# A decoder kernel: four one-hot products on column strips together, key rows by transposing

## The chip, the cores and the metric

The kernel runs on one core of a Trainium2 chip. The metric is the device time of the core in microseconds, the median of several executions. Besides these, one execution was recorded by the hardware profiler; all durations below come from that one.

## What is computed

The program is a decoder of two layers on x of 2 x 512 x 128 in float32 (batch 2, sequence 512, width 128, 16 heads of 8). Each layer adds an attention, a cross attention to 77 context rows and a feed-forward part, each on a layer norm of x. Two parts matter here.

Layer 0's attention lets only the 31 queries per head that score highest on a sample attend (u is 31 here); every other position gets the mean of V:

```python
_, top_idx = jax.lax.top_k(M, u)
Q_reduce = jnp.take_along_axis(Q, top_idx[..., None], axis=2)
attn_scores = jnp.einsum('bhud,bhsd->bhus', Q_reduce, K) / scale
attn_probs = jax.nn.softmax(attn_scores, axis=-1)
context = jnp.einsum('bhus,bhsd->bhud', attn_probs, V)
out = jnp.broadcast_to(V_mean, (batch, H, seq_len, HD))
out = out.at[b_idx, h_idx, top_idx].set(context)
```

Layer 1's attention is a linear recurrence with a decay per head, computed by chunks. Keys, values and receptances are projections of x mixed with its neighbour in time:

```python
xk = x + xx * time_maa_k
k = (xk @ w_k.T).reshape(Bs, Ts, H, N).transpose(0, 2, 3, 1)
y = rr @ kk * Wmat @ vv + rr @ state * wb
state = ws * state + kk * wk @ vv
```

## The kernel before

The program is written by hand for each engine: five instruction streams (TensorE, ScalarE, VectorE, GpSimd and SyncE for the DMAs) that run in the order in which they stand and meet only at semaphores (`wait_ge`, `then_inc`). Nothing reorders them. PSUM is one tile `ps` of 8 banks of 128 x 512 floats. B = 2 batches, CB = 4 blocks of 128 positions in each, G = 4 groups of 4 heads.

**Selected attention.** The indices of the selected queries are turned into rows `diag`, spread by TensorE (L473) into banks 0 and 1, and compared on VectorE with the position: `OH` (L1393), eight one-hot blocks of 128 positions x 512 slots, four per batch. TensorE fetches the selected queries of batch b as products of `Qh` and `Ql` (high and low part) with `OH` (L479 and L480, eight products into bank 2 + b). VectorE adds the bias and masks them by head into `Qbd` (L1404, semaphore `qbd`). A second one-hot, `OHT[:, n, :]` (`place(n)`, L1398), puts a group's 128 slots on 512 positions.

The loop over n runs over the 8 pairs of batch and group, and TensorE works in it at several depths: scores of n (L495, bank n % 2), the four turnings of the probabilities of n - 1 (L503), the values of n - 2 (L513, eight small matmul records into 32 columns), and for n - 3 the product that places the group's result `dg` at its positions:

```python
i = mm(ps[32 * g:32 * g + 32, 6 + b, :], dg[:, m, :], OHT[:, m, :], start=True, stop=True)
```

This is L521. It has 128 rows and 32 columns and writes partitions 32g to 32g + 31 of bank 6 + b. VectorE's stream in iteration n: maximum of the scores (L1410), its scaling `nb` (L1411), `place(n + 4)` while n < 4, then for n - 2 the reciprocal (L1422) and the two steps that make `dg` (L1425, L1427). ScalarE: exp of n (L1131), with a read-out of its sum, then the copy of the turned probabilities of n - 1 (L1138), and after n = 6 the copy of bank 6, `attended(0)` (L1124). `a_output(0)` (L486), the output projection of batch 0, stands at n = 8 on TensorE. VectorE adds it to x and takes the statistics of the next layer norm (L1322, L1305 to L1310) in its iteration n = 8, ahead of the last two `dg`. `attended(1)` and `a_output(1)` follow the last L521.

**Recurrence.** TensorE projects, for each batch, the receptances (bank 4), the keys with channels on the partitions (`r_project_k`, L670 and L671, bank 5 or 7), and, in `r_project_rows`, the keys and the values with positions on the partitions (`mixed_rows`, L677 and L678: for each block of 128 positions one product with the present row and one with the row before, both 128 x 128). ScalarE spreads the receptances by head (`rbd`, L1206), copies the keys to `KTr` (L1211, semaphore `r_kt`) and the values to `V_tm` (L1215, `r_vt`). VectorE multiplies the key rows by the decay into `Ktm` (L1609, `r_kv`) and the receptances into `Rw` (L1603). Then for each chunk c of 128 positions: scores (L817, four row strips), VectorE's product with the decay table (L1654), the state product (L826, `Ktm` with `V_tm`), VectorE's masking and adding of the state (L1665 to L1671), and the outputs (L833, L841, on column strips). `r_project_rows(0)` stands between the scores of c = 0 and the turning of batch 1's normalised rows (`turn_batch(3, 1, 7)`, L331), which waits for the copied values, since it uses their bank. `r_project_rows(1)` stands behind the outputs of chunk 0 and ahead of the state product of chunk 1.

`keep_warm` (L325) is a product of constants into a bank that is free. In the profile a float32 matmul is two records, a turning (transpose) is one.

Of the kernel before, what the change touches and what calls it, by code (L numbers as in the profile page):

```python
# [5 lines left out]
ALU = mybir.AluOpType  # L6
# [8 lines left out]
P = 128  # L15
D = 128
B, S = 2, 512
T = B * S
NT = T // P
CB = S // P  # L20
# [4 lines left out]
G = H // 4  # L25
# [28 lines left out]
def build(nc, x, sidx, consts, small, selx, bdx, cols, rows, wa, wb, ctxt, wm, rw, wr, tdrow, urow, w1, w2, rwf, ebias, out):  # L54
    with ExitStack() as ctx:
# [5 lines left out]
        def s(name):  # L61
            if name not in made:
                made[name] = ctx.enter_context(nc.semaphore(name))
            return made[name]

        ps = ctx.enter_context(nc.psum_tensor("ps", [P, 8, 512], F32))
# [3 lines left out]
        ident, ones, inv_s = cst[:, 0:P], cst[:, P:2 * P], cst[:, 2 * P:3 * P]  # L70
# [4 lines left out]
        iota_pc = sm[:, 16:20]  # L75
# [242 lines left out]
        def _(pe):  # L318
# [154 lines left out]
                mm(ps[:, b, :], ones_r[:, :], diag[b], start=True, stop=True).then_inc(s("ib_ps"), 1)  # L473
            keep_warm(6, 5)
            pe.wait_ge(s("vm"), B)
            for b in range(B):
                pe.wait_ge(s("oh"), b + 1)
                for c in range(CB):
                    mm(ps[:, 2 + b, :], Qh[:, b, c * P:(c + 1) * P], OH[:, CB * b + c, :], start=(c == 0), stop=False)  # L479
                    i = mm(ps[:, 2 + b, :], Ql[:, b, c * P:(c + 1) * P], OH[:, CB * b + c, :], start=False, stop=(c == CB - 1))  # L480
                i.then_inc(s("qs_ps"), 1)
# [8 lines left out]
            for n in range(NG + 3):  # L490
                if n < NG:
                    b, g = n // G, n % G
                    pe.wait_ge(s("qbd"), b + 1)
                    pe.wait_ge(s("a_exp"), n - 1) if n >= 2 else pe.wait_ge(s("oh"), B)
                    mm(ps[:, n % 2, :], Qbd[:, b, 4 * g:4 * g + 4, :].rearrange("p h n -> p (h n)"), KT[:, b, :],  # L495
                       start=True, stop=True).then_inc(s("ag_ps"), 1)
                m = n - 1
                if 0 <= m < NG:
                    b, g = m // G, m % G
                    pe.wait_ge(s("a_exp"), m + 1)  # L500
                    pe.wait_ge(s("pta"), m - 1) if m >= 2 else pe.wait_ge(s("qbd"), B)
                    for c in range(CB):
                        i = tr(ps[:, 2 + m % 2, c * P:(c + 1) * P], Pa[:, m % 2, c * P:(c + 1) * P], ident)  # L503
                    i.then_inc(s("pta_ps"), 1)
                if n == NG:
                    a_output(0)
                m = n - 2
                if 0 <= m < NG:
                    b, g = m // G, m % G
                    pe.wait_ge(s("pta"), m + 1)  # L510
                    pe.wait_ge(s("dg"), m - 1) if m >= 2 else pe.wait_ge(s("qbd"), B)
                    for c in range(CB):
                        i = mm(ps[:, 4 + m % 2, 0:32], PTa[:, m % 2, c * P:(c + 1) * P],  # L513
                               V_tm[:, CB * b + c, 32 * g:32 * g + 32], start=(c == 0), stop=(c == CB - 1))
                    i.then_inc(s("pva_ps"), 1)
                m = n - 3
                if m >= 0:
                    b, g = m // G, m % G
                    pe.wait_ge(s("dg"), m + 1)
                    pe.wait_ge(s("oht"), m + 1)  # L520
                    i = mm(ps[32 * g:32 * g + 32, 6 + b, :], dg[:, m, :], OHT[:, m, :], start=True, stop=True)  # L521
                    if g == G - 1:
                        i.then_inc(s("ao_ps"), 1)

            def context(l, k, pairs):
# [146 lines left out]
            def mixed_rows(bank, b, i):  # L673

                for j in range(CB):
                    o = ps[:, bank, j * P:(j + 1) * P]
                    mm(o, now(b, j), wmix[:, i, 0, :], start=True, stop=False)  # L677
                    r = mm(o, before(b, j), wmix[:, i, 1, :], start=False, stop=True)  # L678
                return r
# [13 lines left out]
            def r_project_rows(b):  # L693

                if b:
                    pe.wait_ge(s("rbd"), 4)
                    pe.wait_ge(s("r_kv"), 3)
                mixed_rows((6, 4)[b], b, 1).then_inc(s("r_pj_ps"), 1)
                if b:
                    pe.wait_ge(s("r_kt"), 2)  # L700
                else:
                    pe.wait_ge(s("x_up"), 3 * NT)
                mixed_rows(7, b, 2).then_inc(s("r_pj_ps"), 1)

# [586 lines left out]
        def _(dve):  # L1291
# [95 lines left out]
            for j in range(4):  # L1387
                i = V.tensor_copy(idxcol[32 * j:32 * j + 32, :], idxT[:, j::4])
            link(i)
            for b in range(B):  # L1390
                dve.wait_ge(s("ib_ps"), b + 1)
                for c in range(CB):
                    i = V.tensor_scalar(OH[:, CB * b + c, :], ps[:, b, :], iota_pc[:, c:c + 1], None, ALU.is_equal)  # L1393
                i.then_inc(s("oh"), 1)

            def place(n):

                V.tensor_scalar(OHT[:, n, :], iota_row, idxcol[:, n:n + 1], None, ALU.is_equal).then_inc(s("oht"), 1)  # L1398

            for b in range(B):  # L1400
                place(2 * b)
                place(2 * b + 1)
                dve.wait_ge(s("qs_ps"), b + 1)
                V.scalar_tensor_tensor(out=Qbd[:, b, :, :], in0=ps[:, 2 + b, :].rearrange("p (h n) -> p h n", h=H),  # L1404
                                       scalar=col("a_bq"), in1=hmask.unsqueeze(2).broadcast_to([P, H, SLOTS]),
                                       op0=ALU.add, op1=ALU.mult).then_inc(s("qbd"), 1)
            for n in range(B * G + 2):
                if n < B * G:
                    dve.wait_ge(s("ag_ps"), n + 1)
                    link(V.tensor_reduce(nmx[:, n:n + 1], ps[:, n % 2, :], AXX, ALU.max))  # L1410
                    V.tensor_scalar(nb[:, n:n + 1], nmx[:, n:n + 1], -ASCALE, None, ALU.mult).then_inc(s("nb"), 1)  # L1411
                if n < B * G - 4:
                    place(n + 4)
                if n == B * G:
                    dve.wait_ge(s("xb"), 1)
                    add_residual(6, 0, "x_up", "a_op_ps")
                    ln_stats(1, 0)
                m = n - 2
                if m >= 0:
                    b, g = m // G, m % G  # L1420
                    dve.wait_ge(s("a_exp"), m + 1)
                    link(V.reciprocal(rinv[:, m:m + 1], rsum[:, m:m + 1]))  # L1422
                    dve.wait_ge(s("pva_ps"), m + 1)
                    dve.wait_ge(s("vm"), B)
                    link(V.scalar_tensor_tensor(out=dgt[:, m, :], in0=ps[:, 4 + m % 2, 0:32], scalar=rinv[:, m:m + 1],  # L1425
                                                in1=Vmb[:, b, 32 * g:32 * g + 32], op0=ALU.mult, op1=ALU.subtract))
                    V.tensor_tensor(dg[:, m, :], dgt[:, m, :], slotmask, ALU.mult).then_inc(s("dg"), 1)  # L1427
# [570 lines left out]
```

## Time and profile before

| | us |
|---|---|
| median of 3 runs | 394.54 |
| lowest, highest | 393.71, 395.9 |
| the profiled execution | 397.59 |
| its span (first to last instruction) | 395.8 |
| TensorE matmul busy | 353.0 |
| VectorE busy | 266.5 |
| ScalarE busy | 144.6 |
| GpSimd busy | 63.0 |

Times in rows are microseconds from the start of the span. PE is TensorE, PEld its weight loads, DVE VectorE, ACT ScalarE, POOL GpSimd. A row of the timeline has the start, the duration, engine, line, operation, output and inputs, shape, and the number of instructions; in brackets is the time for which the engine was idle before, and what released it. The last of a run of matmuls has a modelled end, so a row of several is longer than the time until the next can start. In the chain of waits each piece lasts until the next one begins. The clock line gives TensorE's granted clock in 40 equal slices of 9.9 us, in tenths of full speed (9 is 90% or more).

### The profile page before, as it was taken

Reading aid. Unit: us, or ns where it says so; the run is one execution under the profiler, and the core shown is the slowest. Engines: PE = TensorE matmul, PEld = TensorE weight load, DVE = VectorE, ACT = ScalarE, POOL = GpSimd, SP = SyncE. Lnnn points to the kernel's source line nnn. Section 1 sums busy time; section 2 is a strip of 40 time slices with the busy share of each in tenths; the row PEclk is TensorE's granted clock in tenths of the full one; section 3 lists DMA queues with packets and bytes.
Section 4 is the critical chain, followed back from the end, with each engine's and each line's share of the span. In section 5 each row is a group of like instructions: output and inputs, shape, how many; then the busy total and the mean of one; then the engine's idle time right before and its main releaser. Section 6 shows DMA issues by size and latency. Waiting matters only on the chain.

```text
span 395.8 us, 5601 instructions
## 1 busy us (share of the span) xinstructions
PE 353.0 (89%) x2102; PEld 209.9 (53%) x2102; DVE 266.5 (67%) x693; ACT 144.6 (37%) x285; POOL 63.0 (16%) x72
## 2 busy tenths in 40 slices
PE   8967787998999899799999988999788999998990
PEld 3655555945564353345448765655434434546690
DVE  5356998698457554866985654786855447977855
ACT  0665671303331556125420133014124450267450
POOL 3402838000003100110000110000121001432301
PEclk9986997559999999979999999999999999899996
DMA  7600000000000000000000020000000000000010
GB/s 269 240 2 2 1 0 2 0 0 0 2 0 29 0 2 1 2 0 0 1 2 2 0 107 2 2 2 2 0 2 0 2 0 2 0 0 3 0 28 26
DMA packets 5070, 7.25 MB, mean 18 GB/s; under 512 B 1331, under 2 KB 3891, under 8 KB 4915
## 3 DMA queue, kind: packets, MB, share of 16 engines
q1 hardware_dynamic: 5043, 6.89, 5.1%
q8 instruction: 17, 0.28, 0.3%
q14 instruction: 10, 0.08, 0.1%
HBM read 6.36 MB, written 0.52 MB: 17 GB/s over the span
## 4 chain that ended last, share of the span: by engine, by line
PE 61%; DVE 22%; issue 7%; ACT 6%; POOL 2%; DMA 1%; POOLq 0%; DVEq 0%; ACTq 0%
DVE Mx L1360 5%; PE ps L725 4%; PE ps L574 4%; PE ps L727 4%; PE ps L750 3%; PE ps L555 3%; PE ps L587 2%; PE ps L817 2%; ACT bd L1053 2%; PE ps L591 2%; PE ps L430 2%; PE ps L929 2%; PE ps L841 2%; PE ps L495 2%; PE ps L521 2%
## 5 line engine op out<-in xcount | busy, mean ns | idle before, releaser
L1833 POOL TENSOR_TENSOR rstd<-veps,half 128x4 f32<-128x4 f32 x14 | 14.3, 1023 | 237.4 <-DVE veps L1310 223.0
L1360 DVE TENSOR_REDUCE Mx<-ps 128x4 f32<-128x1024 f32 x32 | 36.9, 1215 | 9.2 <-PE ps L430 9.2
L325 PE MATMUL ps<-half 128*128 128x512 bf16 (+1 forms) x138 | 40.5, 424 | 1.1 <-POOL xnT L1867 1.1
L1438 DVE TENSOR_REDUCE mxp<-ps 128x8 f32<-128x616 f32 x32 | 24.6, 797 | 15.5 <-PE ps L555 15.0
L430 PE MATMUL ps<-bd,Qp 128*128 128x512 f32 x64 | 23.6, 475 | 4.6 <-ACT Qp L1058 3.3
L325 PEld LDWEIGHTS ps<-half 128*128 128x128 bf16 x138 | 14.9, 113 | 23.6 <-issue 15.2
L574 PE MATMUL ps<-Qh_f,Kbd 32*103 32x512 f32 x96 | 22.3, 623 | 1.1 <-ACT mneg L1153 0.8
L1018 ACT ACTIVATE xnT<-ps 128x512 f32<-128x512 f32 x8 | 4.8, 599 | 50.0 <-PE ps L331 50.0
L555 PE MATMUL ps<-Kbd,Qh_f 32*128 32x308 f32 x128 | 22.2, 456 | 0.6 <-DVE mxp L1438 0.5
L1654 DVE TENSOR_TENSOR big<-ps,Wtab 128x512 f32<-128x512 f32 x32 | 19.8, 682 | 2.0 <-PE ps L817 2.0
L725 PE MATMUL ps<-xnT,wm_sb 128*128 128x512 f32 x36 | 20.3, 648 | 0.8 <-ACT xnT L1018 0.8
L1167 ACT ACTIVATE aux<-ps 103x512 f32<-103x512 f32 x32 | 16.8, 599 | 9.1 <-PE ps L575 9.1
L727 PE MATMUL ps<-xnT,wm_sb 128*128 128x512 f32 x36 | 19.3, 617 | 0.0
L430 PEld LDWEIGHTS ps<-bd,Qp 128*128 128x128 f32 x64 | 12.9, 225 | 9.3 <-issue 5.4
L575 PE MATMUL ps<-mneg,indT 32*103 32x512 f32 x48 | 17.5, 791 | 0.0
L929 PE MATMUL ps<-wm_sb,xnT 128*128 128x512 f32 x32 | 15.8, 625 | 0.1
L1316 DVE TENSOR_SCALAR xn_tm<-x_tm,mv,rstd 128x128 f32<-128x128 f32 x48 | 14.6, 368 | 1.9 <-POOL rstd L1833 1.6
L555 PEld LDWEIGHTS ps<-Kbd,Qh_f 32*128 32x128 f32 x128 | 10.0, 183 | 8.1 <-DVE mxp L1438 4.9
L1273 ACT ACTIVATE big<-ps,colsb 128x512 f32<-128x512 f32 x16 | 11.6, 774 | 6.6 <-PE ps L945 6.4
L1131 ACT ACTIVATE aux<-ps,nb 128x512 f32<-128x512 f32 x8 | 5.5, 688 | 22.7 <-DVE nb L1411 22.7
L1053 ACT ACTIVATE bd<-ps,sm 128x256 fp32r<-128x256 f32 x32 | 12.1, 490 | 4.0 <-PE ps L405 4.0
L1305 DVE BATCH_NORM_STATS2 st<-x_tm 128x6 f32<-128x128 f32 x48 | 10.5, 281 | 3.8 <-DMA x_tm<-x_dram 3.4
(333 smaller groups left out, 748.0 us busy)
## 6 DMA issues: line engine op xcount, KB each, us to landing
wm_sb<-wm_dram SPq DMA_DIRECT2D x1, 1728.0 KB, 7.4
wm_sb<-w_dram SPq DMA_DIRECT2D x2, 512.0 KB, 4.1
cst<-consts_dram SPq DMA_DIRECT2D x1, 640.0 KB, 3.9
x_tm<-x_dram SPq DMA_DIRECT2D x2, 256.0 KB, 3.4
rowsb<-rows_dram SPq DMA_DIRECT2D x1, 512.0 KB, 5.5
wb_sb<-wb_dram SPq DMA_DIRECT2D x1, 512.0 KB
out_dram<-aux SPq DMA_DIRECT2D x2, 256.0 KB, 2.3
wr_sb<-wr_dram SPq DMA_DIRECT2D x1, 320.0 KB, 6.8
```

The source lines that it names most:

```text
L325: mm(ps[:, bank, 0:cols], const16[:, 0:P], const16[:, 0:cols], start=True, stop=True)
L430: i = mm(ps[:, pair + v, :], Qp[:, g, b * S + j * P:b * S + (j + 1) * P], bda[:, m % 4, 2 * v:2 * v + 2, :], start=True, stop=True)
L555: mm(ps[:, bank + v, 0:4 * NC], QTx[rows, b, j * P:(j + 1) * P], Kbd[rows, l, b, 0:4 * NC], start=True, stop=True).then_inc(s("x_s_ps"), 1)
L574: mm(ps[0:CW, g, :], Kbd[rows, l, b, cols], QTx[rows, b, :], start=True, stop=False)
L575: mm(ps[0:CW, g, :], indT[rows, cols], mneg[rows, b, :], start=False, stop=True).then_inc(s("x_st_ps"), 1)
L725: mm(ps[:, g, :], wm_sb[:, i * P:(i + 1) * P], xnT[:, b, 1:S + 1], start=True, stop=True).then_inc(s("g_ps"), 1)
L727: mm(ps[:, u, :], wm_sb[:, (NM + i) * P:(NM + i + 1) * P], xnT[:, b, 1:S + 1], start=True, stop=True).then_inc(s("u_ps"), 1)
L929: i = mm(ps[:, HB[c % 3] + v, :], xnchunk(c), w1_sb[:, v * 512:(v + 1) * 512], start=True, stop=True)
L1053: i = A(bda[:, u % 4, j, :], ps[:, 7, v * NS:(v + 1) * NS], ACT.Copy, scale=quad[:, j:j + 1])
L1360: V.tensor_reduce(Mx[:, j, b, 4 * g:4 * g + 4], ps[:, pair:pair + 2, :].rearrange("p v (h n) -> p (v h) n", n=NS), AXX, ALU.max).then_inc( ...
L1438: V.tensor_reduce(mxp[:, b, j, 64 * u:64 * u + 64:HD].rearrange("p (v h) -> p v h", v=2), ps[:, bank:bank + 2, 0:4 * NC].rearrange("p v (h ...
L1654: V.tensor_tensor(Pr[:, m % 2, 4 * q:4 * q + 4, :], ps[:, q, :].rearrange("p (h t) -> p h t", h=4), Wtab[:, 4 * q:4 * q + 4, :], ALU.mult) ...
```

## The change

Three things are edited. (1) On TensorE the eight placing products no longer stand one in each iteration n = 3 to 10; the four of a batch stand together at n = 6 and n = 10, on the four column strips of one bank, with one wait for all their inputs. (2) The order of the prologue is new: TensorE fetches the selected queries of batch 0, takes the scores of n = 0, and only then fetches those of batch 1. VectorE makes the query blocks of batch 0 between the seventh and the eighth one-hot block, those of batch 1 after the maximum of n = 0, and `place(n)` stands in iteration n for all eight. (3) In `r_project_rows` the key rows are no longer products of x with the mixed weights: the keys already projected and copied (`KTr`) are transposed, four transposes per batch, and the wait for `r_kt` stands in front of them.

```diff
--- before.py
+++ after.py
@@ -473,7 +473,9 @@
                 mm(ps[:, b, :], ones_r[:, :], diag[b], start=True, stop=True).then_inc(s("ib_ps"), 1)
             keep_warm(6, 5)
             pe.wait_ge(s("vm"), B)
-            for b in range(B):
+
+            def selected_queries(b):
+
                 pe.wait_ge(s("oh"), b + 1)
                 for c in range(CB):
                     mm(ps[:, 2 + b, :], Qh[:, b, c * P:(c + 1) * P], OH[:, CB * b + c, :], start=(c == 0), stop=False)
@@ -490,15 +492,19 @@
             for n in range(NG + 3):
                 if n < NG:
                     b, g = n // G, n % G
+                    if n == 0:
+                        selected_queries(0)
                     pe.wait_ge(s("qbd"), b + 1)
-                    pe.wait_ge(s("a_exp"), n - 1) if n >= 2 else pe.wait_ge(s("oh"), B)
+                    pe.wait_ge(s("a_exp"), n - 1) if n >= 2 else pe.wait_ge(s("oh"), n + 1)
                     mm(ps[:, n % 2, :], Qbd[:, b, 4 * g:4 * g + 4, :].rearrange("p h n -> p (h n)"), KT[:, b, :],
                        start=True, stop=True).then_inc(s("ag_ps"), 1)
+                if n == 0:
+                    selected_queries(1)
                 m = n - 1
                 if 0 <= m < NG:
                     b, g = m // G, m % G
                     pe.wait_ge(s("a_exp"), m + 1)
-                    pe.wait_ge(s("pta"), m - 1) if m >= 2 else pe.wait_ge(s("qbd"), B)
+                    pe.wait_ge(s("pta"), m - 1) if m >= 2 else pe.wait_ge(s("qbd"), m + 1)
                     for c in range(CB):
                         i = tr(ps[:, 2 + m % 2, c * P:(c + 1) * P], Pa[:, m % 2, c * P:(c + 1) * P], ident)
                     i.then_inc(s("pta_ps"), 1)
@@ -513,14 +519,14 @@
                         i = mm(ps[:, 4 + m % 2, 0:32], PTa[:, m % 2, c * P:(c + 1) * P],
                                V_tm[:, CB * b + c, 32 * g:32 * g + 32], start=(c == 0), stop=(c == CB - 1))
                     i.then_inc(s("pva_ps"), 1)
-                m = n - 3
-                if m >= 0:
-                    b, g = m // G, m % G
-                    pe.wait_ge(s("dg"), m + 1)
-                    pe.wait_ge(s("oht"), m + 1)
-                    i = mm(ps[32 * g:32 * g + 32, 6 + b, :], dg[:, m, :], OHT[:, m, :], start=True, stop=True)
-                    if g == G - 1:
-                        i.then_inc(s("ao_ps"), 1)
+                if n in (G + 2, 2 * G + 2):
+                    b = (n - 3) // G
+                    pe.wait_ge(s("dg"), G * (b + 1))
+                    pe.wait_ge(s("oht"), G * (b + 1))
+                    for g in range(G):
+                        i = mm(ps[32 * g:32 * g + 32, 6 + b, :], dg[:, G * b + g, :], OHT[:, G * b + g, :],
+                               start=True, stop=True)
+                    i.then_inc(s("ao_ps"), 1)
 
 
             def context(l, k, pairs):
@@ -695,10 +701,11 @@
                 if b:
                     pe.wait_ge(s("rbd"), 4)
                     pe.wait_ge(s("r_kv"), 3)
-                mixed_rows((6, 4)[b], b, 1).then_inc(s("r_pj_ps"), 1)
-                if b:
-                    pe.wait_ge(s("r_kt"), 2)
-                else:
+                pe.wait_ge(s("r_kt"), b + 1)
+                for j in range(CB):
+                    i = tr(ps[:, (6, 4)[b], j * P:(j + 1) * P], KTr[:, b, j * P:(j + 1) * P], ident)
+                i.then_inc(s("r_pj_ps"), 1)
+                if b == 0:
                     pe.wait_ge(s("x_up"), 3 * NT)
                 mixed_rows(7, b, 2).then_inc(s("r_pj_ps"), 1)
 
@@ -1387,30 +1394,38 @@
             for j in range(4):
                 i = V.tensor_copy(idxcol[32 * j:32 * j + 32, :], idxT[:, j::4])
             link(i)
-            for b in range(B):
+            def place(n):
+
+                V.tensor_scalar(OHT[:, n, :], iota_row, idxcol[:, n:n + 1], None, ALU.is_equal).then_inc(s("oht"), 1)
+
+            def one_hot(b, cs):
+
                 dve.wait_ge(s("ib_ps"), b + 1)
-                for c in range(CB):
+                for c in cs:
                     i = V.tensor_scalar(OH[:, CB * b + c, :], ps[:, b, :], iota_pc[:, c:c + 1], None, ALU.is_equal)
-                i.then_inc(s("oh"), 1)
-
-            def place(n):
-
-                V.tensor_scalar(OHT[:, n, :], iota_row, idxcol[:, n:n + 1], None, ALU.is_equal).then_inc(s("oht"), 1)
-
-            for b in range(B):
-                place(2 * b)
-                place(2 * b + 1)
+                if cs[-1] == CB - 1:
+                    i.then_inc(s("oh"), 1)
+
+            def query_blocks(b):
+
                 dve.wait_ge(s("qs_ps"), b + 1)
                 V.scalar_tensor_tensor(out=Qbd[:, b, :, :], in0=ps[:, 2 + b, :].rearrange("p (h n) -> p h n", h=H),
                                        scalar=col("a_bq"), in1=hmask.unsqueeze(2).broadcast_to([P, H, SLOTS]),
                                        op0=ALU.add, op1=ALU.mult).then_inc(s("qbd"), 1)
+
+            one_hot(0, range(CB))
+            one_hot(1, range(CB - 1))
+            query_blocks(0)
+            one_hot(1, range(CB - 1, CB))
             for n in range(B * G + 2):
                 if n < B * G:
                     dve.wait_ge(s("ag_ps"), n + 1)
                     link(V.tensor_reduce(nmx[:, n:n + 1], ps[:, n % 2, :], AXX, ALU.max))
                     V.tensor_scalar(nb[:, n:n + 1], nmx[:, n:n + 1], -ASCALE, None, ALU.mult).then_inc(s("nb"), 1)
-                if n < B * G - 4:
-                    place(n + 4)
+                if n < B * G:
+                    place(n)
+                if n == 0:
+                    query_blocks(1)
                 if n == B * G:
                     dve.wait_ge(s("xb"), 1)
                     add_residual(6, 0, "x_up", "a_op_ps")
```

## Rows read from the trace of the kernel before

**Rows 1.** The page of the kernel before: span, TensorE's granted clock, chain by engine.

```profile
span 395.8 us, 5601 instructions
...
PEclk9986997559999999979999999999999999899996
...
PE 61%; DVE 22%; issue 7%; ACT 6%; POOL 2%; DMA 1%; POOLq 0%; DVEq 0%; ACTq 0%
```

**Rows 2.** Chain of waits, 80 to 130 us: start us, us, what.

```profile
95.71 0.86 PE ps L495 x2
...
97.82 0.94 PE ps L495 x2
...
100.01 0.97 PE ps L521 x2
100.98 1.06 PE ps L495 x2
...
104.27 1.05 PE ps L495 x2
...
118.57 1.63 PE ps L521 x4
```

**Rows 3.** Timeline of PE, cross attention, one part: start us, us, engine, line.

```profile
149.18 1.06 PE L587 MATMUL ps<-aux,headsum 103*32 103x512 f32 x8
150.06 1.04 PE L591 MATMUL ps<-aux,Vst 103*32 103x512 f32 x8
```

**Rows 4.** Timeline, selected attention's prologue and first iterations.

```profile
84.89 5.36 DVE L1393 TENSOR_SCALAR bd<-ps,sm 128x512 fp32r<-128x512 f32 x8
...
90.30 0.50 PE L479 MATMUL ps<-bd,Qh 128*128 128x512 f32 x1 [0.20 <-DVE bd L1393]
...
90.95 0.75 DVE L1404 SCALAR_TENSOR_TENSOR aux<-ps,colsb,sm 128x512 f32<-128x512 f32 x1
...
92.25 1.88 PE L495 MATMUL ps<-KT,aux 128*128 128x512 f32 x4
...
95.40 0.69 ACT L1131 ACTIVATE aux<-ps,nb 128x512 f32<-128x512 f32 x1 [0.40 <-DVE nb L1411]
...
96.08 0.59 ACT L1138 ACTIVATE aux<-ps 128x512 f32<-128x512 f32 x1
...
97.40 0.48 DVE L1398 TENSOR_SCALAR big<-cst,idxcol 128x512 f32<-128x512 f32 x1
```

**Rows 5.** Timeline, the last iteration of the loop.

```profile
112.84 0.69 ACT L1131 ACTIVATE aux<-ps,nb 128x512 f32<-128x512 f32 x1 [1.28 <-DVE nb L1411]
...
113.42 0.19 ACT L1131 ACTIVATION_READ_ACCUMULATOR aux<-ps,nb 128x1 f32 x1
...
114.04 0.66 PE L503 MATMUL ps<-cst,aux 128*128 128x128 f32 x4
```

**Rows 6.** Chain of waits, recurrence, 220 to 300 us: start us, us, what.

```profile
232.04 0.42 PE ps L677 x2
...
235.85 0.61 ACT V_tm L1215
...
248.32 0.22 PE ps L826 x2
```

**Rows 7.** Timeline, recurrence, around the rows of K and V.

```profile
234.42 1.12 DVE L1316 TENSOR_SCALAR xn_tm<-x_tm,mv,rstd 128x128 f32<-128x128 f32 x4 [0.52 <-POOL rstd L1833]
...
236.50 0.66 PE L331 MATMUL ps<-cst,xn_tm 128*128 128x128 f32 x4 [0.69 <-ACT V_tm L1215]
...
244.51 0.46 PE L677 MATMUL ps<-wmix,xnT 128*128 128x128 f32 x2 [0.66 <-DVE aux L1603]
...
248.58 0.29 DVE L1665 TENSOR_TENSOR Um<-ps,cst 128x128 f32<-128x128 f32 x1 [1.82 <-PE ps L826]
```

**Rows 8.** Busy by stretches: us, engines busy (records), PEclk, DMA share, GB/s.

```profile
88.00:92.00 4.00, 3.79 (x15) 2.78 (x16) 4.00 (x8) 0.00 (x0) 0.00 (x0) 0.96 0.00 0
...
280.00:285.00 5.00, 2.93 (x17) 1.84 (x18) 4.83 (x16) 0.33 (x2) 1.13 (x1) 1.00 0.00 0
```

More of the change, by code:

```diff
@@ L1389, in _ @@
             link(i)
-            for b in range(B):
-                dve.wait_ge(s("ib_ps"), b + 1)
-                for c in range(CB):
-                    i = V.tensor_scalar(OH[:, CB * b + c, :], ps[:, b, :], iota_pc[:, c:c + 1], None, ALU.is_equal)
-                i.then_inc(s("oh"), 1)
             def place(n):
                 V.tensor_scalar(OHT[:, n, :], iota_row, idxcol[:, n:n + 1], None, ALU.is_equal).then_inc(s("oht"), 1)
-            for b in range(B):
-                place(2 * b)
-                place(2 * b + 1)
+            def one_hot(b, cs):
+                dve.wait_ge(s("ib_ps"), b + 1)
+                for c in cs:
+                    i = V.tensor_scalar(OH[:, CB * b + c, :], ps[:, b, :], iota_pc[:, c:c + 1], None, ALU.is_equal)
+                if cs[-1] == CB - 1:
+                    i.then_inc(s("oh"), 1)
+            def query_blocks(b):
                 dve.wait_ge(s("qs_ps"), b + 1)
```

## Prediction

> **What bounds the kernel now.** I read the page first: the span is 395.8 us, TensorE holds 61% of the chain that ended last, VectorE 22%, and the clock line shows full rate but for a few stretches [rows 1]. The profiled execution took 397.59 us, so 1.79 us lie around its span; the median of the runs shown is 394.54 us, 3.05 us less. I work out a difference in microseconds and take it from the median. A change of 0.5% (2.0 us) is about what a measurement here can tell from none.
>
> Then the chain of waits through the selected attention [rows 2]. It stays on TensorE for iteration after iteration. L495 (scores of iteration n) of n=2 begins at 95.71, of n=3 at 97.82: 2.11 us, without a product of L521. From n=3 on each iteration holds one L521: those of n=4 and n=5 begin at 100.98 and 104.27, a period of 3.29 us, of which L521 is 0.97 to 0.98. So nothing hides L521 in n=3 to n=7; an edit there shows in the end time as long as TensorE stays the last to be ready.
>
> Why is L521 dear? It uses a column strip of 32 of the array's 128, and streams 512 columns in two records (0.43 us apart, 0.98 with what the switch to strips and back adds). The cross attention has four such strip products side by side: the eight records of L587 begin at 149.18, the next eight at 150.06, so four products of 103 by 512 hold the engine for 0.88 us together, 1.06 to the last end, into one bank [rows 3].
>
> The recurrence: the rows of K and V are one run of TensorE in the chain, from 232.04 to 235.85 for batch 0 and from 244.51 to 248.32 for batch 1, 3.8 us each [rows 6, 7]. Half of its thirty-two equal records are the keys': 1.8 us, with 0.2 of the 3.8 left to start and end, 0.11 a record.
>
> **The change, part by part.** Attention, **products together.** Five L521 leave n=3 to n=7, one group of four comes back in n=6. The group is bounded by 0.88 us (strips fully beside each other) and 3.9 us (4 x 0.98, one after the other) [rows 2, 3]; I take 1.07, the length of L587's eight, which are alike in strip, columns and bank. The period without product lies between 2.11 (measured once, n=2) and 2.31 (3.29 - 0.98) [rows 2]; I take 2.15, since most of the difference is L495 that restarts after the strip. Cover: ScalarE has exp, read-out and copy, 0.69 + 0.19 + 0.59 = 1.5 [rows 4, 5]; VectorE has the maximum, its scale, the placing row, reciprocal and two dg steps, and it had all of them in n=2 too, which took 2.11. The placing one-hot (0.48, L1398) [rows 4] now stands in all eight iterations, where four had it. I cost it at nothing, behind TensorE's 2.15; were VectorE the pace, it would cost at most 4 x 0.48 = 1.9.
>
> **Prologue, reordered.** Before, VectorE made all eight one-hot parts (0.67 each, from 84.89), two placings, then the blocks of batch 0 (0.75), two placings, the blocks of batch 1 [rows 4]. The first query product ends at 90.10 (0.20 idle before 90.30). After the change VectorE has seven parts by 89.6, makes block 0 from 90.15 to 90.9, and L495 of n=0 starts at 90.95 instead of 92.25; TensorE idles 0.85 us for it. The second query product, 1.95 us long (90.30 to 92.25), follows behind L495's two records from 91.85, and L495 of n=1 starts at 93.8, ends at 94.9. VectorE makes block 1 from 94.1 to 94.9, then the maximum and its scale; in n=7 exp started 2.0 after L495 (110.85 by the period, 112.84) [rows 2, 5], so exp of n=1 starts near 95.85 instead of 95.40. ScalarE is in order: its copy of n=0, queued behind, comes at 96.7 instead of 96.08; the values product L513 waits for that, and L495 of n=3 stands behind L513. So n=3 begins 0.63 **later**, at 98.45. The early start of n=0 is given back in n=1. Bounds: 0 (if the order of copies lets it catch up) and 1.1 late. The four placings taken out lay around VectorE's waits for the query products; they are in this sum.
>
> **Loop:** L495 of n=7 begins at 98.45 + 4 x 2.15 + 1.07 = 108.12; before at 104.27 + 2 x 3.29 = 110.85. It is 2.7 earlier. The turning of n=7 waits for exp: before, exp started at 112.84, 2.0 after L495, and its read-out ended at 113.61, and TensorE came at 114.04 because L521 held it [rows 5]. Now exp is last: 108.12 + 2.0 + 0.8 and a hand-over of 0.1 = 111.0. Gain 3.0.
>
> **End:** L521 of m=5 to 7 also go, but there the chain runs over VectorE: residual, statistics, then dg of the last two groups; they all move with the turning and the output products behind it. The last group of four then waits for all dg, where before two of the four strips had been done; from 118.57 to 120.20 L521 ran for m=6 and 7 [rows 2]. As strips run beside each other, four cost only 0.1 more than the last one. **Attention: -2.9 us**, between -2.0 and -3.8.
>
> **Recurrence.** Per batch, sixteen records (1.78 us) give way to four transposes, 0.66 to the last end and about 0.48 in the queue (L503, same shape) [rows 5]. 1.3 us saved per batch. The new wait for the copied keys costs nothing: scores of the same batch, ahead in the queue, wait for it in batch 0; in batch 1 it is moved ahead of the transposes, while the wait for rbd, made by ScalarE after the keys, already stands there. Behind it wait the V rows and the state product, which come earlier too.
> Batch 0: the V copy moves from 235.85 to 234.55; the turning behind it started at 236.50, but it needs rows that VectorE normalises until 234.42 + 1.12 = 235.54 [rows 7]. It ends near 235.9 instead of 237.16: 1.25 remain, VectorE being late next. Batch 1: VectorE idles 1.82 before 248.58 for the product behind these rows [rows 7]; 1.3 fit inside. No gain if another wait held it: -1.25 - 1.3 = **-2.55**; bounds 0 and -2.7.
>
> **Sum:** -2.9 - 2.55 = -5.45: the profiled execution goes to 392.1, the median to **389.1 us**.
>
> **Rivals.**
> (1) The attention gives nothing net: the prologue is a full 1.1 late and VectorE or ScalarE paces the loop at about 2.8 us (4 x 0.65 more). For: VectorE gets four more placings, and how much it has to spare no row says. Against: the 2.11 of n=2, with exp, copy and placing all in it. Total -2.55: 391.9.
> (2) The recurrence gain is hidden behind ScalarE and VectorE (blocks of the next batch, decay of queries). For: TensorE waits 0.66 us at 244.51 [rows 7]. Against: that chain starts from the turning itself. Total -2.9: 391.6.
> (3) Strips fed from 128 rows do not overlap: 3.9 per group instead of 1.07, both exposed: +5.6, no change in all, 394.7. Against: L587 with 103 rows.
> (4) **Slower: the clock.** Its mean over 88 to 92 is 0.96, so it rose from half at about 88.3, after TensorE had been nearly always busy (3.79 of 4.00 us) [rows 8]. Now TensorE waits 0.85 us at 90.1, and again for block 1's chain. If the clock falls or never rises here, each iteration at half rate adds about 2.15 us; from three on the gain is eaten (6.45 over 5.45). Four: +3.15, 397.7. Against: 280 to 285 had TensorE busy 2.93 of 5.00 and the clock stayed full [rows 8].
 Against: the loop of the attention, with four turnings in each iteration, ran at full clock [rows 1]. The Trainium skill ("TensorE: Matmul & The Clock Gate", Part 4, PE-mode transpose) says that transposes do not count as busy in the same way for the clock gate; that would speak against this change, and no run here shows it.
> (6) Both gains hidden, the change only moves waits: 394.5.
>
> **How the numbers follow.** Forecast 0.64, (1) 0.12, (2) 0.08, (3) 0.03, (4) 0.06, (5) 0.03, (6) 0.04. Faster by over 0.5% (under 392.6): forecast, 1 and 2, 0.84. Same: 3, 5, 6, 0.10. Slower: 0.06. The low end is both bounds of the parts, -3.8 - 2.7 = -6.5 (388.0), and 1.1 more for the scatter of runs (393.71 to 395.9), 386.9; the high end takes in rivals 1 and 2 and 0.3 of scatter, 392.2. Left out: 3 to 6 and the tails, under 2 in 10.
>
> **What would show it.** In the changed profile: L495 about 2.2 apart in n=3 to n=5, one gap of 3.2 at n=6; eight records of the grouped product in about 1.07; exp of n=1 later than 95.40 and that of n=0 near 93.0; TensorE idle for exp before the last turning; eight transposes of the keys; V copies 1.3 earlier relative to the scores; the wait before 248.58 down to 0.5. The prediction is wrong if the group takes over 2 us, if L495 stay 2.6 or more apart, if the clock line shows a half stretch at 90 to 115 or 230 to 250, or if the stage ends less than 2 us earlier.

## The result and the profile after

The changed kernel takes 393.44 us (median of 16 executions, 389.67 to 398.09), the kernel before 395.75 us in 16 executions beside it. The ratio is 0.9942 with a 95% interval of 0.9914 to 0.9971: 2.3 us faster, between 1.1 and 3.4. The ratios and the mean clocks below leave out executions that took over 1.5% longer than the fastest of their kernel (3 of the changed kernel's 16). Forecast were 5.45 us, and 389.1 us with a range up to 392.2, so both the time and the size of the gain were missed.

The profiled execution took 393.12 us. Its page, the same lines as [rows 1]:

```profile
span 391.3 us, 5547 instructions
...
PEclk9997998569989899899999999999988999999997
...
PE 61%; DVE 23%; issue 7%; ACT 4%; POOL 3%; DMA 1%; POOLq 0%; DVEq 0%; ACTq 0%
```

The span is 4.5 us shorter than that of before. The profiled execution of before, 397.59 us, was a long one (its median is 395.75). Of the 4.5 us, 2.3 lie ahead of anything that was edited: the first one-hot block begins at 82.57 and not at 84.89. So I measure stages from their own start. The clock line differs as well. It has an 8 at 108 to 117 and another at 127 to 137 us, where before had only nines.

The chain through the attention, to be held against [rows 2]:

```profile
82.57 2.74 DVE bd L1405 x4
...
95.58 0.94 PE ps L499 x2
...
97.77 0.94 PE ps L499 x2
...
99.96 0.94 PE ps L499 x2
...
104.34 0.99 PE ps L527 x8
105.34 1.06 PE ps L499 x2
```

L499 is the scores product (L495 before), L527 the placing product (L521). Scores are now 2.19 us apart (97.77 - 95.58), where they were 3.29, and the group of four holds TensorE for 1.00 us (104.34 to 105.34). By the timeline the iteration with four products takes 3.28 us, no more than one with a single product took before (3.29). From the first one-hot block to the scores of n = 3 it takes 13.0 us; before 12.9 (97.82 - 84.89).

The timeline of the same stage (start, duration, engine, line; the brackets give the idle time before and what ended it), which answers to [rows 4, 5]:

```profile
87.60 0.75 DVE L1412 SCALAR_TENSOR_TENSOR aux<-ps,colsb,sm 128x512 f32<-128x512 f32 x1 [0.33 <-PE ps L482]
...
88.41 1.12 PE L499 MATMUL ps<-KT,aux 128*128 128x512 f32 x2 [0.84 <-DVE aux L1412]
...
93.18 0.69 ACT L1138 ACTIVATE aux<-ps,nb 128x512 f32<-128x512 f32 x1 [1.92 <-DVE nb L1424]
...
93.86 0.59 ACT L1145 ACTIVATE aux<-ps 128x512 f32<-128x512 f32 x1
...
108.18 0.66 PE L509 MATMUL ps<-cst,aux 128*128 128x128 f32 x4 [0.53 <-ACT aux L1138]
...
113.30 1.94 PE L527 MATMUL ps<-big,attnT 128*32 128x512 f32 x8 [1.86 <-DVE attnT L1442]
...
115.16 1.12 PE L331 MATMUL ps<-cst,xn_tm 128*128 128x128 f32 x4
```

What to see: query blocks of batch 0 at 87.60, scores of n = 0 right behind at 88.41, exp of n = 1 at 93.18. The last turning of the loop starts at 108.18, 25.61 us after the first one-hot block. Before it was 114.04 - 84.89 = 29.15. That is 3.54 us earlier. Then comes the row that the prediction had not looked for: TensorE is idle for **1.86 us** ahead of the last group, which then takes **1.94 us** where four strip products of this shape take 1.06 [rows 3], and the turnings behind it take 1.12 where the same four took 0.66 [rows 7]. Both are nearly twice as long, so the granted clock is the place to look. Busy time by stretches, as in [rows 8] (the third number from the end is the granted clock):

```profile
104.00:125.00 21.00, 17.97 (x113) 10.40 (x112) 13.77 (x49) 6.38 (x12) 4.54 (x4) 0.92 0.04 14
...
109.00:112.00 3.00, 2.43 (x23) 2.32 (x21) 2.04 (x11) 0.47 (x1) 0.00 (x0) 1.00 0.00 0
112.00:116.00 4.00, 2.71 (x12) 1.04 (x13) 2.20 (x11) 0.69 (x1) 1.04 (x1) 0.61 0.01 2
116.00:120.00 4.00, 3.87 (x25) 2.04 (x23) 2.08 (x10) 1.28 (x2) 0.00 (x0) 0.96 0.06 17
...
125.00:140.00 15.00, 14.28 (x87) 6.77 (x83) 7.40 (x11) 7.43 (x15) 0.53 (x2) 0.89 0.00 0
225.00:250.00 25.00, 23.01 (x230) 14.77 (x232) 18.22 (x43) 7.21 (x17) 2.41 (x6) 1.00 0.12 44
```

TensorE's granted clock falls from 2.4 to 1.2 GHz for a part of 104 to 125 us and again for a part of 125 to 140 us. The first fall comes at 112.9 us, in the last 0.4 us of the wait that ends at 113.30.

The recurrence, against [rows 7]: L706 is the transposing of the keys.

```profile
227.50 0.66 PE L706 MATMUL ps<-cst,Ql_f 128*128 128x128 f32 x4
...
229.98 0.60 ACT L1222 ACTIVATE V_tm<-ps 128x512 f32<-128x512 f32 x1 [3.18 <-PE ps L684]
...
230.63 0.83 PE L331 MATMUL ps<-cst,xn_tm 128*128 128x128 f32 x4 [0.69 <-ACT V_tm L1222]
...
238.76 0.63 PE L706 MATMUL ps<-cst,Ql_f 128*128 128x128 f32 x4 [0.61 <-issue]
...
241.44 0.29 DVE L1680 TENSOR_TENSOR Um<-ps,cst 128x128 f32<-128x128 f32 x1 [0.39 <-PE ps L833]
```

The V copy comes 2.5 us after the transposes begin (229.98 - 227.50), 3.8 after the key rows began before [rows 6]. VectorE's wait for the state product has shrunk from 1.82 to 0.39 us. From the first scores' product with the decay table to the last gating (start to start) it takes 45.8 us against 48.5.

### The profile page after: what moved, and what is told of

Same layout as the page of the kernel before. It is cut to its first block, busy times and chain, and to the rows that moved or that the text cites. A ratio compares the mean times of both kernels' runs of the same rounds, so it can differ in the third digit from the quotient of the medians.

```text
span 391.3 us, 5547 instructions
## 1 busy us (share of the span) xinstructions
PE 345.6 (88%) x2078; PEld 205.5 (53%) x2078; DVE 266.4 (68%) x693; ACT 144.5 (37%) x285; POOL 62.9 (16%) x72
## 4 chain that ended last, share of the span: by engine, by line
PE 61%; DVE 23%; issue 7%; ACT 4%; POOL 3%; DMA 1%; POOLq 0%; DVEq 0%; ACTq 0%
DVE Mx L1367 6%; PE ps L580 5%; PE ps L732 4%; PE ps L734 4%; PE ps L561 4%; PE ps L757 3%; PE ps L824 3%; PE ps L593 2%; PE ps L597 2%; PE ps L848 2%; PE ps L936 2%; PE ps L499 2%; DVE st L1312 2%; PE ps L676 2%; PE ps L581 2%
## 5 line engine op out<-in xcount | busy, mean ns | idle before, releaser
L325 PE MATMUL ps<-half 128*128 128x512 bf16 (+1 forms) x138 | 41.5, 432 | 1.1 <-POOL xnT L1882 1.1
L580 PE MATMUL ps<-Qh_f,Kbd 32*103 32x512 f32 x96 | 23.9, 686 | 0.9 <-ACT mneg L1160 0.8
L732 PE MATMUL ps<-xnT,wm_sb 128*128 128x512 f32 x36 | 19.6, 627 | 0.8 <-ACT xnT L1025 0.8
L734 PE MATMUL ps<-xnT,wm_sb 128*128 128x512 f32 x36 | 18.9, 609 | 0.0
L581 PE MATMUL ps<-mneg,indT 32*103 32x512 f32 x48 | 18.3, 861 | 0.0
L430 PEld LDWEIGHTS ps<-bd,Qp 128*128 128x128 f32 x64 | 12.2, 217 | 10.5 <-issue 5.9
L936 PE MATMUL ps<-wm_sb,xnT 128*128 128x512 f32 x32 | 15.0, 597 | 0.4 <-issue 0.2
L1312 DVE BATCH_NORM_STATS2 st<-x_tm 128x6 f32<-128x128 f32 x48 | 10.5, 280 | 3.9 <-DMA x_tm<-x_dram 3.6
L1468 DVE RECIPROCAL big<-ps 128x256 f32<-128x256 f32 x4 | 7.0, 1752 | 8.5 <-PE ps L593 8.5
```

The costliest lines, as they stand in the source:

```text
L325: mm(ps[:, bank, 0:cols], const16[:, 0:P], const16[:, 0:cols], start=True, stop=True)
L430: i = mm(ps[:, pair + v, :], Qp[:, g, b * S + j * P:b * S + (j + 1) * P], bda[:, m % 4, 2 * v:2 * v + 2, :], start=True, stop=True)
L580: mm(ps[0:CW, g, :], Kbd[rows, l, b, cols], QTx[rows, b, :], start=True, stop=False)
L581: mm(ps[0:CW, g, :], indT[rows, cols], mneg[rows, b, :], start=False, stop=True).then_inc(s("x_st_ps"), 1)
L732: mm(ps[:, g, :], wm_sb[:, i * P:(i + 1) * P], xnT[:, b, 1:S + 1], start=True, stop=True).then_inc(s("g_ps"), 1)
L734: mm(ps[:, u, :], wm_sb[:, (NM + i) * P:(NM + i + 1) * P], xnT[:, b, 1:S + 1], start=True, stop=True).then_inc(s("u_ps"), 1)
```

## The experiments

The stage of the attention is measured in every trace from the start of the first one-hot block to the start of the first query copy of the cross attention (ScalarE, L1146 before). "Clock" is TensorE's mean granted clock over 104 to 125 us in the profiled execution, and then its mean over the whole program and all the executions that the ratio counts. Stages come from one execution of each kernel, ratios from 6 to 13.

| kernel | idle ahead of last group | stage, us | clock 104 to 125 | clock, program | ratio (95%) |
|---|---|---|---|---|---|
| before | no | 38.1 | 1.00 | 0.952 | 1 |
| changed | 1.86 | 36.0 | 0.92 | 0.944 | 0.9942 (0.9914 to 0.9971) |
| e1 attention alone | 1.87 | 36.5 | 0.92 | 0.944 | 0.9994 (0.9960 to 1.0028) |
| e2 recurrence alone | no | 38.2 | 1.00 | 0.952 | 0.9936 (0.9901 to 0.9971) |
| e3 changed, again | 1.87 | 35.9 | 0.92 | 0.941 | 0.9970 (0.9938 to 1.0002) |
| e4 before, again | no | 38.2 | 1.00 | 0.951 | 0.9993 (0.9955 to 1.0032) |
| e5 products alone | 1.86 | 36.0 | 0.92 | 0.935 | 1.0035 (0.9998 to 1.0073) |
| e6 prologue alone | no | 38.2 | 1.00 | 0.957 | 0.9995 (0.9968 to 1.0022) |
| e7 one filler | filled | 34.6 | 1.00 | 0.951 | 0.9867 (0.9824 to 0.9911) |
| e8 second batch spread | filled | 34.9 | 1.00 | 0.952 | 0.9872 (0.9830 to 0.9915) |
| e9 last group alone | 1.86 | 39.3 | 0.92 | 0.948 | 1.0059 (1.0018 to 1.0099) |
| e10 four fillers | filled | 34.6 | 1.00 | 0.956 | 0.9815 (0.9767 to 0.9863) |
| e11 one filler, again | filled | 35.0 | 1.00 | 0.950 | 0.9896 (0.9845 to 0.9946) |

**e1, the attention's edits alone.** `r_project_rows` as before:

```diff
-                pe.wait_ge(s("r_kt"), b + 1)
-                for j in range(CB):
-                    i = tr(ps[:, (6, 4)[b], j * P:(j + 1) * P], KTr[:, b, j * P:(j + 1) * P], ident)
-                i.then_inc(s("r_pj_ps"), 1)
+                mixed_rows((6, 4)[b], b, 1).then_inc(s("r_pj_ps"), 1)
...
```

> The attention's edits alone, recurrence as before. Theory (the local gains are what was predicted, and the clock elsewhere hides them): from the first one-hot block to the last copy of bank 7 the stage takes 2.5 us less than before in the profile; the time falls by 2 to 3 us (ratio 0.993 to 0.995) give or take what the clock does elsewhere. Rival (the attention's part gives little, the recurrence carries the result): ratio 0.999 or more, and the stage within 0.5 us of before.

Measured: the stage is 1.6 us shorter and the ratio is 0.9994. The theory (2.5 us, ratio 0.993 to 0.995) is right about the stage only in part and wrong about the time. By the ratio the rival holds, but by the stage it doesn't: the attention's edits shorten the stage and give nothing measurable end to end. The interval of the ratio, 0.9960 to 1.0028, leaves room for a gain of 1.6 us.

**e2, the recurrence's edit alone** (the kernel before with the same lines the other way round).

> Key rows by transposing alone, attention as before. Theory: from the first scores of the recurrence to its last gating 2.7 us less; time lower by 2 to 3 us (ratio 0.993 to 0.995). Rival (the gain is given back because TensorE is less busy and its clock falls behind the recurrence more often): the recurrence is 2.7 us shorter, but the clock line shows one or two more half-rate stretches in the cross attention behind it, and the ratio is 0.998 or more.

Measured: recurrence 45.8 us against 48.5, ratio 0.9936, 2.5 us faster. By the medians the whole gain of the change is here. Its rival falls: the mean clock is 0.952, not lower than before.

**e3, the changed kernel, and e4, the kernel before, once more, unaltered.**

> The changed kernel, unaltered, once more. Theory (the clock's half-rate stretches fall by chance, the local gains are fixed): the stage gains are again 2.5 and 2.7 us, but the half-rate stretches stand in other places than at 112, 129, 163, 282 and 296 us, and the ratio lies between 0.986 and 0.995. Rival (the change itself causes these stretches): they stand at the same steps of the work again, within 3 us.

> The kernel before, unaltered, as a kernel of its own: what a comparison of equals gives here. Ratio between 0.996 and 1.004 by either theory. Chance theory: half-rate stretches in other places than 167 to 173 and 344 to 348 us; with the rival they stand there again.

Measured: e4 gives 0.9993, as equals should, and full clock over 104 to 125 us. One row of it:

```profile
104.00:125.00 21.00, 20.45 (x115) 11.58 (x113) 12.08 (x48) 6.96 (x14) 2.13 (x3) 1.00 0.05 14
```

e3 gives 0.9970, outside the range of the theory. Its interval reaches 1: the same kernel is 2.3 us faster in one comparison and 1.2 us in the other. It has the half-rate part in 104 to 125 us again, at the same idle 1.87 us. There is none at 125 to 140 us this time, nor near 164. The two at 283 and 297 us are there again (281 and 294), but such stretches also stand in kernels without the attention's edits: e2 has one at 284, e4 one at 289. So three of the five stand at the same steps, as the rival said, and two are gone; only the first is found in no kernel without the idle time.

**e5, the products together, all else as before; e6, the prologue and the placings alone.** e5 is the diff's block `if n in (G + 2, 2 * G + 2)` in the kernel before, e6 is e1 with that block undone.

> The four products of a batch together, all else of the kernel before (its prologue, its placings, its recurrence). Theory (products together gain about 3.3 us in the loop, the new prologue costs about 0.6 of it or nothing, and the empty place ahead of the last group brings a half-rate stretch): the stage from the first one-hot block to the first query copy of the cross attention takes 35.5 to 36.5 us against 38.1, TensorE idles 1.5 to 2 us ahead of the last group, and a half-rate stretch begins there. Rival (the prologue's order, not the products, brings the gain): stage 37.5 or more.

> The new prologue and the placings in all eight iterations, with the products one per iteration as before, recurrence as before. Theory (the early scores of n = 0 are mostly given back in n = 1): the stage is 37.4 to 38.7 us against 38.1; TensorE is not idle ahead of the last product and no half-rate stretch begins between 105 and 120 us. Rival (the prologue is a gain of its own, or brings the stretch): stage under 37.2 us, or a half-rate stretch there.

Measured: e5's stage is 36.0 us, the changed kernel's own length, and e6's is 38.2, that of before. So the reordered prologue is worth nothing in these two, and the placings in every iteration are hidden. e5 on the timeline of TensorE:

```profile
113.97 1.94 PE L521 MATMUL ps<-big,attnT 128*32 128x512 f32 x8 [1.86 <-DVE attnT L1427]
115.83 1.12 PE L331 MATMUL ps<-cst,xn_tm 128*128 128x128 f32 x4
```

The same 1.86 and the same 1.94 us, without the new prologue. Its mean clock is the lowest of all (0.935), and although its stage is 2.1 us shorter than before, its ratio is 1.0035 (0.9998 to 1.0073). The gain of the products is lost again outside the stage.

**e7, a filler ahead of the last group.** If the idle time makes the clock fall, work without a purpose in it should bring the gain out:

```diff
                     b = (n - 3) // G
+                    if b:
+                        keep_warm(8, 0)
                     pe.wait_ge(s("dg"), G * (b + 1))
```

> The changed kernel with eight products of constants (1.7 us at full clock) ahead of the wait for the last group's inputs. Theory (the stretch at half clock at the end of the attention is made by TensorE's idle 1.87 us there): no half-rate stretch begins between 110 and 120 us, the last group takes 1.07 instead of 1.94 us, the stage is 35.2 us or less, the mean clock over the runs rises from 0.941 towards 0.95, and the ratio is 0.990 to 0.994. Rival (the stretches have another cause, or fall by chance): a half-rate stretch stands there as often as before and the ratio stays at 0.994 to 0.997.

Timeline and clock of e7:

```profile
110.28 1.67 PE L325 MATMUL ps<-half 128*128 128x512 bf16 x7
...
112.09 1.06 PE L529 MATMUL ps<-big,attnT 128*32 128x512 f32 x8
...
113.09 0.66 PE L331 MATMUL ps<-cst,xn_tm 128*128 128x128 f32 x4
```

```profile
104.00:125.00 21.00, 19.60 (x121) 11.06 (x121) 14.24 (x46) 6.29 (x13) 5.07 (x5) 1.00 0.05 14
```

The constants run from 110.28 to 111.95, into the idle time; the group takes 1.06, the turnings 0.66. The stage is 34.6 us, 1.4 less than in the changed kernel, and the ratio 0.9867, more than the theory expected.

**e8, real work in the same place.** Batch 0's four stay together, those of batch 1 stand at n = 8 (two), 9 and 10:

```diff
-                if n in (G + 2, 2 * G + 2):
...
+                ms = [(0, 1, 2, 3)] if n == G + 2 else {2 * G: [(4, 5)], 2 * G + 1: [(6,)], 2 * G + 2: [(7,)]}.get(n, [])
+                for m in (ms[0] if ms else ()):
```

> The changed kernel, but with the products of batch 1 spread again over the last three iterations (two at n = 8, one at n = 9, one at n = 10), where VectorE is the late one; those of batch 0 stay together. Theory: they fill TensorE's idle ahead of the last one (1.87 us falls under 1), they cost nothing because the last dg is waited for anyway, no half-rate stretch begins between 110 and 120 us, ratio 0.990 to 0.994. Rival: stage as long as the changed kernel's 36.0 us or longer, since single products hold up the values product.

```profile
111.13 1.05 PE L527 MATMUL ps<-big,attnT 128*32 128x512 f32 x4
112.11 1.08 PE L519 MATMUL ps<-V_tm,aux 128*128 128x32 f32 x8
113.37 1.63 PE L527 MATMUL ps<-big,attnT 128*32 128x512 f32 x4 [0.18 <-DVE attnT L1442]
```

TensorE's products of m = 4 and 5 start at 111.13, the last two at 113.37 after an idle time of 0.18. The stage is 34.9 us and the clock stays full. Ratio 0.9872, the same as e7 but without any filler: these products did no harm where they stood, behind a late engine.

**e9, the idle time without the gain.** The kernel before, its batch 0 one product per iteration, its batch 1 together at the end:

```diff
-                if m >= 0:
+                if 0 <= m < G or m == NG - 1:
+                    for m in ([m] if m < G else range(G, NG)):
...
```

> The kernel before with one edit: batch 1's four products together behind the last dg, batch 0's one per iteration as before. Theory (the empty place ahead of the last group costs the clock): TensorE idles 1.5 to 2.5 us there, a half-rate stretch begins between 110 and 125 us, the mean clock over the runs is about 0.94 against 0.95 of before, and what leaves the loop (about 1 us, the product of n = 7) is lost again or more: ratio 0.998 to 1.006. Rival (the low mean clock of the runs with grouped products comes from the shorter loop, batch 0's group): no stretch there, clock as before, ratio 0.996 to 0.999.

```profile
118.33 2.24 PE L522 MATMUL ps<-big,attnT 128*32 128x512 f32 x8 [1.86 <-DVE attnT L1428]
120.50 1.00 PE L331 MATMUL ps<-cst,xn_tm 128*128 128x128 f32 x4
```

```profile
104.00:125.00 21.00, 18.48 (x109) 11.68 (x108) 10.26 (x44) 7.06 (x14) 1.04 (x1) 0.92 0.02 5
```

The stage is 1.2 us longer than before, the group takes 2.24 us and the ratio is 1.0059: one edit that only gathers four products makes the kernel slower by 0.6%. This tells the two causes apart. The shorter loop of batch 0 is not in this kernel, the idle 1.86 us and the half clock are. The loss is at the upper end of what the theory expected. It had counted on about 1 us leaving the loop, and only 0.3 left: the last turning starts 28.8 us after the first one-hot block instead of 29.15.

**e10, three more fillers, and e11, e7 again.** In e10 `keep_warm(6, 2)` ahead of `output_half(1, 0)` becomes 13, `keep_warm(7, 2)` ahead of `r_output(1)` 13, and `keep_warm(4, 2)` ahead of `turn_batch(4, 1, 7)` 12.

> The changed kernel with the filler ahead of the last group and three more: seven products of constants more ahead of the first output product of the cross attention's second batch, six more ahead of the recurrence's last output product, eight more ahead of the turning of the last normalised rows of that layer, where TensorE idles 1.69, 1.36 and 1.90 us. Theory: the half-rate stretches near 160 and 280 us go, the mean clock rises to 0.96 or more, and the time is 1 to 3 us below the kernel with the one filler. Rival (fillers at half clock take twice as long and hold up the work behind them): the same or slower than with the one filler.

> The changed kernel with the one filler ahead of the last group, once more, beside the two others on one chip. Theory: again ratio 0.985 to 0.991, no half-rate stretch between 110 and 120 us. Rival (the first reading was luck): ratio 0.993 or more.

e10 behind the recurrence:

```profile
271.07 2.97 PE L325 MATMUL ps<-half 128*128 128x512 bf16 x13
274.10 1.16 PE L880 MATMUL ps<-wr_sb,aux 128*128 128x128 f32 x8
...
276.17 2.75 PE L325 MATMUL ps<-half 128*128 128x512 bf16 x12
279.10 1.10 PE L331 MATMUL ps<-cst,xn_tm 128*128 128x128 f32 x4 [0.17 <-DVE xn_tm L1325]
```

The idle 1.36 ahead of L880 (the last output product) is gone and the 1.90 ahead of L331 is 0.17. Ratio 0.9815, 7.3 us faster than before, on the same chip on which e11 gives 0.9896. The intervals of the two overlap a little; by medians e10 is 3.7 us the faster, more than the 1 to 3 expected. The clock follows the theory less well: its mean is 0.956, short of 0.96, and behind the filled waits a half-rate stretch still begins at 290 us. Near 160 us the trace has none, but five of the twelve kernels without the filler there have none either. So the three fillers pay together, and which of them pays is open. e11 confirms e7: stage 35.0, full clock.

```profile
104.00:125.00 21.00, 19.81 (x129) 11.62 (x128) 14.70 (x54) 7.01 (x15) 3.93 (x4) 1.00 0.04 14
```

## Why the prediction was wrong

**Step by step.** The loop's period was forecast at 2.15 and measured 2.19, the group at 1.07 and measured 1.06. The prologue was forecast 0.63 us late and measured 0.1 (13.0 against 12.9 us to the scores of n = 3; e6 agrees). I had worked with the first query product's end of before, 5.2 us after the first one-hot block, and it came at 5.0. The last turning of the loop was forecast 3.0 us earlier and came 3.54 earlier. The recurrence was forecast at 2.55 and gave 2.7, by its own mechanism: 1.3 to 1.4 per batch, VectorE's wait down to 0.39 where "0.5" stood.

**The step that failed is "End"**: "As strips run beside each other, four cost only 0.1 more than the last one." From the last turning of the loop to the first query copy it is 9.0 us in the kernel before, 9.0 to 9.1 in the four kernels with full clock there (e7, e8, e10, e11), and 10.4 in the changed one. So at full clock the step is right. What it left out is what the gathered products had been doing for TensorE. At n = 8 and 9, L521 ran between the values products while VectorE made the residual, the statistics and the last dg. Taken out of there they leave TensorE idle 1.86 us. In all five kernels with that idle time the granted clock falls within the last 0.6 us of it, and in none of the eight without it. From the last turning to the first query copy it is 10.3 to 10.5 us in those five, so the fall costs 1.3 to 1.5 us in the stage; against e7 the changed kernel's stage is 1.4 longer (36.0 against 34.6). With full clock the attention's part is worth 3.1 to 3.5 us, more than the 2.9 forecast; with the fall it is 2.1.

**The second thing it put at nothing** is the clock in the rest of the program: the sum takes the time outside the two edited stages as fixed. That is the larger part of the miss, about 2.5 us, and it is followed below.

**Rival (4) had the kind right and the place wrong.** It looked for a lower clock at the idle 0.85 us of the prologue. No trace with that idle time has a new fall there (e6: full clock over 104 to 125, mean 0.957), and it was priced by whole iterations of the loop. Its reading of the rows was also off: 3.79 of 4.00 us is TensorE's busy time over 88 to 92 us, mostly behind the rise at 88.3 and not ahead of it. Something smaller is true of the prologue, though. In the new order the scores of n = 0 follow directly on the fetch of batch 0, which runs while the clock may still be at half. Where the mean clock over the first 4 us of the stage is 0.53 to 0.56 (e1, e8, e11), the scores of n = 3 start 13.1 to 13.2 us after the first one-hot block (by the timeline); where it is 0.62 to 1.00 (changed, e3, e6, e7, e10) 12.8 to 12.9. With the order of before they start at 12.8 either way. This accounts for 0.3 of the 0.5 us between the stages of e1 and the changed kernel.

**Rival (5) falls:** 225 to 250 us, with the transposes, had full clock, and e2's mean clock is 0.952. The rule that was weighed for it (the Trainium skill, "TensorE: Matmul & The Clock Gate", Part 4, PE-mode transpose) speaks of transposes that do not count as busy in the same way. No row here bears it out for eight transposes among matmuls. The same page of the Trainium skill (section "HAM oscillation — how this bites in real kernels") describes matmul bursts that start at half rate because of the wait ahead of them. With e5 and e9 the trace agrees in kind: 1.86 us of waiting, then 1.94 or 2.24 us for what takes 1.06 in e7, where the wait is filled. The waits in this example of the Trainium skill are longer, 3 to 5 us; the 1.86 us measured here were enough.

**From the stages to the 2.3 us.** Stages: -2.1 - 2.7 = -4.8. Measured: -2.3. Some 2.5 us are lost outside both, 1.4 to 3.7 by the interval of the ratio, and 3.6 by the repetition (e3). The mean clock goes with it: 0.942 on the mean of 56 executions of the five kernels with the idle time, 0.952 on that of 52 executions of six without it (e2, e4, e6, e7, e8, e11). Cut into parts, the spans of single executions look like this (us; the cuts are at the first one-hot block, the first query copy, the first reciprocal of the cross attention, the recurrence's first product with the decay table and its last gating):

| kernel | up to the attention | attention | cross attention | up to the recurrence | recurrence | rest |
|---|---|---|---|---|---|---|
| before | 84.9 | 38.1 | 31.3 | 81.2 | 48.5 | 111.8 |
| changed | 82.6 | 36.0 | 32.7 | 79.7 | 45.8 | 114.5 |
| e3 | 83.2 | 35.9 | 31.3 | 78.3 | 45.9 | 114.2 |
| e5 | 83.3 | 36.0 | 32.7 | 79.7 | 48.6 | 113.4 |
| e7 | 81.4 | 34.6 | 31.3 | 78.3 | 45.9 | 113.4 |
| e9 | 84.4 | 39.3 | 31.3 | 78.2 | 48.5 | 114.6 |

In three of the five (changed, e1, e5) a second half-rate stretch follows at 125 to 140 us, and the cross attention's part takes 32.7 us instead of 31.3; in none of the eight others is there one. That it comes from the first is likely from these counts, but no run shows how, since the work and the waits at that place are the same in all (0.56 us idle). The part up to the recurrence holds no edit at all, and it goes by the clock alone: 78.2 to 78.3 us in the six traces with full clock over 158 to 175 us, 79.7 to 79.8 in the four with 0.90 there, 81.1 to 81.2 in the three with 0.80. Kernels with and without the idle time stand in both of the first two groups, so this part belongs to chance as far as the runs show. The rest behind the recurrence is longer in all twelve other kernels than in the trace of before (112.8 to 114.6 against 111.8), and why the changed kernel is near the long end of it stays open. e7 and e11, at full clock in the attention, gain 5.2 and 4.1 us by their ratios where their stages say 6.2 and 5.9.

**The chances.** "Faster", at 0.84, was to mean more than 0.5%. The median gain of 0.58% says so, but its interval (0.3% to 0.9%) doesn't settle it, and the repetition gives 0.3%. The range was too narrow because it took the clock of one execution for granted; a fall of the clock was given 0.06 and only as a loss of several microseconds, not as something that takes half of a gain. One of the signs of being wrong that the prediction named, a half stretch at 90 to 115 us, is what the trace showed.

## What to carry to other kernels

When a change takes work from TensorE, ask for each place what is late there. In a loop that TensorE paces, the time is won. Where another engine is late, nothing is won, and the new idle time can bring the clock down for the work behind it: leave such products where they stood (e8) or fill the wait (e7). And compare stages from their own start in several executions. Two traces of one and the same kernel, e7 and e11, differ by 2.8 us already where the first edited stage begins (81.4 and 84.2 us).

## What was not expected of the hardware

An idle time of 1.86 us on TensorE came with a fall to half rate in five traces of five, while idle times of the same length elsewhere were not always: behind the recurrence TensorE waits 1.9 us in twelve of these kernels, and eight of the twelve traces show a half-rate part over 270 to 292 us (the clock's mean there is 0.92 to 0.93) while four show full clock. The four gathered products behind the wait took 1.93 to 1.94 us in four kernels and 2.24 in the fifth. And a stretch of idle time in one place went with a lower mean clock of the whole program, 0.942 against 0.952.
